# Spreading side work over finer slots in a fused attention and int8 feed-forward kernel, and taking zeroed rows out of its maximum pass

## What was changed

- ScalarE's affine operations (normalising, scaling to int8, subtracting the magic number) now run after single exps of a step, not in one run after its four exps; the second norm and the scaling are placed apart, at steps 21, 25, 29, 33 and 24, 28, 32, 36.
- VectorE's side operations name the slot (the fill of the maximum pass) behind which they run, and several are placed a step earlier.
- GpSimd's rotary steps for the second half of the heads start in step 30 rather than 36, and those of the first half are shifted.
- SyncE's queue is reordered: stack loads stand ahead of the moves of attention output and of the reciprocals.
- The maximum pass reads 96 partitions of the stacks instead of 128, the scores 98 instead of 128. The transfers that zeroed rows 96 and 97 (4 for each group) and the memsets of rows 96 to 127 are gone.

```diff
+LAST_SLOT = 9
 VECTOR_SIDE = {
-    2: [("stats", 0), ("stats", 1), ("stats", 2), ("stats", 3)],
-    3: [("stats", 4), ("stats", 5), ("stats", 6), ("stats", 7)],
-    4: [("aggr", 0), ("aggr", 1)], 5: [("sums", 1)], 6: [("shift", 0)], 10: [("scale", 1)],
-    16: [("add", 0), ("row_stats", 0), ("row_stats", 1)], 17: [("row_aggr", 0)],
-    19: [("shift_rows", 0), ("add", 1), ("row_stats", 2), ("row_stats", 3)], 20: [("row_aggr", 1)],
-    22: [("add", 2), ("row_stats", 4), ("row_stats", 5), ("amax", 0), ("row_scale", 0)],
-    23: [("shift_rows", 1), ("row_aggr", 2)],
-    25: [("add", 3), ("row_stats", 6), ("row_stats", 7), ("amax", 1), ("row_scale", 1)],
-    26: [("shift_rows", 2), ("quantT", 0), ("row_aggr", 3)],
-    28: [("amax", 2), ("row_scale", 2), ("shift_rows", 3)], 29: [("finish", 0), ("sums", 0)],
-    31: [("quantT", 1), ("amax", 3), ("row_scale", 3)], 34: [("scale", 0)], 35: [("finish", 1)],
-    36: [("quantT", 2)], 38: [("finish", 2)], 40: [("quantT", 3)], 42: [("finish", 3)],
+    2: [(0, "stats", 0), (1, "stats", 1), (2, "stats", 2), (2, "stats", 3)],
+    3: [(0, "stats", 4), (0, "stats", 5), (1, "stats", 6), (1, "stats", 7)],
+    4: [(0, "aggr", 0), (1, "aggr", 1)], 5: [(0, "sums", 1)], 6: [(0, "shift", 0)], 11: [(0, "scale", 1)],
+    15: [(LAST_SLOT, "add", 0)],
+    16: [(0, "row_stats", 0), (1, "row_stats", 1), (2, "row_aggr", 0)],
+    18: [(3, "add", 1)],
+    19: [(0, "shift_rows", 0), (0, "row_stats", 2), (1, "row_stats", 3), (2, "row_aggr", 1)],
+    21: [(LAST_SLOT, "add", 2)],
+    22: [(0, "shift_rows", 1), (1, "row_stats", 4), (2, "row_stats", 5), (3, "amax", 0), (4, "row_scale", 0)],
+    23: [(0, "row_aggr", 2)], 24: [(3, "add", 3)],
+    25: [(0, "row_stats", 6), (1, "row_stats", 7), (LAST_SLOT, "quantT", 0)],
+    26: [(0, "amax", 1), (1, "row_scale", 1), (2, "shift_rows", 2), (2, "row_aggr", 3)],
+    28: [(0, "shift_rows", 3), (3, "finish", 0)], 31: [(0, "sums", 0)],
+    30: [(0, "amax", 2), (1, "row_scale", 2), (3, "quantT", 1)],
+    34: [(0, "amax", 3), (1, "row_scale", 3), (3, "finish", 1)],
+    35: [(LAST_SLOT, "quantT", 2)], 37: [(LAST_SLOT, "finish", 2)],
+    39: [(LAST_SLOT, "quantT", 3)], 41: [(LAST_SLOT, "finish", 3)], 45: [(0, "scale", 0)],
 }
...
 SCALAR_SIDE = {
-    7: [("norm", 0), ("norm", 1)], 8: [("norm", 2), ("norm", 3)], 9: [("norm", 4), ("norm", 5)],
-    10: [("norm", 6), ("norm", 7)],
-    21: [("rows", 0)], 24: [("quant", 0), ("rows", 1)], 27: [("quant", 1), ("rows", 2)],
-    30: [("quant", 2), ("rows", 3)], 33: [("quant", 3)],
+    7: [(1, "norm", 0), (2, "norm", 1)], 8: [(1, "norm", 2), (2, "norm", 3)], 9: [(1, "norm", 4), (2, "norm", 5)],
+    10: [(1, "norm", 6), (2, "norm", 7)],
 }
+for j_ in range(4):
+    SCALAR_SIDE[21 + 4 * j_] = [(1, "rows", 2 * j_), (2, "rows", 2 * j_ + 1)]
+    SCALAR_SIDE[24 + 4 * j_] = [(0, "scaled", 2 * j_), (1, "scaled", 2 * j_ + 1), (2, "quant", j_)]
 SCALAR_SIDE = {at(t): x for t, x in SCALAR_SIDE.items()}
-POOL_SIDE = {5: [("power", 0)], 18: [("power2", 0)], 21: [("power2", 1)], 24: [("power2", 2)], 27: [("power2", 3)],
+POOL_SIDE = {5: [("power", 0)], 18: [("power2", 0)], 21: [("power2", 1)], 25: [("power2", 2)], 27: [("power2", 3)],
...
-ROPE_AT = {(0, 1): [0, 2, 1, 2, 1, 3, 3, 2, 3, 3, 2, 2], (0, 2): [2, 2] + [0] * (NC - 2),
-           (1, 3): [3, 2, 2, 1, 3, 3, 3, 2, 3, 2, 3, 1]}
+ROPE_AT = {(0, 1): [0, 0, 2, 2, 2, 3, 2, 3, 2, 3, 2, 3], (0, 2): [2, 2] + [0] * (NC - 2),
+           (1, 2): [0] * 6 + [2, 2, 2, 1, 2, 1], (1, 3): [2, 2, 2, 1, 2, 2, 2, 1, 2, 1, 1, 0]}
...
                         rows = scratch[z][n, part, GH * DK * g:GH * DK * (g + 1), :]
                         sp.dma_start(stack[z][g][DK * j:DK * (j + 1), :, :],
                                      rows.rearrange("(i d) s -> d i s", d=DK)).then_inc(stack_loaded[g], 16)
-                for i in range(GH):
-                    sp.dma_start(stack[0][g][STACK:STACK + 2, i, :], no_max[:, :]).then_inc(stack_loaded[g], 16)
...
@@ -441,13 +446,12 @@
 
                     load_x(b + 1)
                 if body.tail:
-                    store_parts(b, 1, 1, 1)
+                    load_stack(b, 2)
+                    load_stack(b, 3)
                     move_out(b - 1, 3)
                     load_sums(b - 1, 1)
-                    load_stack(b, 2)
+                    load_residual(b - 1)
                     spread_recips(b - 1, 1)
-                    load_residual(b - 1)
-                    load_stack(b, 3)
                 if body.ahead:
                     swap_pairs(b + 1, 0, 0, 0, body.emptied("qk", 0))
                     swap_pairs(b + 1, 0, 0, 1, body.emptied("qk", 1))
@@ -455,36 +459,37 @@
                     swap_pairs(b + 1, 0, 1, 0, body.emptied("qk", 2))
                     store_parts(b + 1, 0, 0, 1)
                     swap_pairs(b + 1, 0, 1, 1, body.emptied("qk", 3))
+                    store_parts(b + 1, 0, 1, 0)
+                    store_parts(b + 1, 0, 1, 1)
+                    load_stack(b + 1, 0)
+                move_out(b, 0, body if body.tail else None)
                 if body.ahead:
-                    store_parts(b + 1, 0, 1, 0)
-                move_out(b, 0, body if body.tail else None)
+                    swap_pairs(b + 1, 1, 0, 0, body.emptied("qk", 4))
                 move_out(b, 1)
                 load_sums(b, 0)
                 if body.ahead:
-                    store_parts(b + 1, 0, 1, 1)
-                    load_stack(b + 1, 0)
-                spread_recips(b, 0)
-                if body.ahead:
+                    swap_pairs(b + 1, 1, 0, 1, body.emptied("qk", 5))
                     load_stack(b + 1, 1)
-                    swap_pairs(b + 1, 1, 0, 0, body.emptied("qk", 4))
-                    swap_pairs(b + 1, 1, 0, 1, body.emptied("qk", 5))
                 if body.tail:
                     store_out(b - 1, 0)
-                move_out(b, 2)
+                if body.ahead:
+                    store_parts(b + 1, 1, 0, 0)
+                    swap_pairs(b + 1, 1, 1, 0, body.emptied("qk", 6))
+                spread_recips(b, 0)
                 if body.tail:
                     store_out(b - 1, 1)
                 if body.ahead:
-                    store_parts(b + 1, 1, 0, 0)
-                    swap_pairs(b + 1, 1, 1, 0, body.emptied("qk", 6))
+                    store_parts(b + 1, 1, 0, 1)
+                    swap_pairs(b + 1, 1, 1, 1, body.emptied("qk", 7))
+                move_out(b, 2)
                 if body.tail:
                     store_out(b - 1, 2)
                 if body.ahead:
-                    store_parts(b + 1, 1, 0, 1)
-                    swap_pairs(b + 1, 1, 1, 1, body.emptied("qk", 7))
+                    store_parts(b + 1, 1, 1, 0)
                 if body.tail:
                     store_out(b - 1, 3)
                 if body.ahead:
-                    store_parts(b + 1, 1, 1, 0)
+                    store_parts(b + 1, 1, 1, 1)
...
-                nc.tensor.matmul(scores[step % RING][:, 0:w], stack[1][g][:, i, P * kb:P * (kb + 1)],
-                                 stack[0][g][:, i, q0:q0 + w], start=True, stop=True).then_inc(scores_ready, 1)
+                nc.tensor.matmul(scores[step % RING][:, 0:w], stack[1][g][0:STACK + 2, i, P * kb:P * (kb + 1)],
+                                 stack[0][g][0:STACK + 2, i, q0:q0 + w], start=True, stop=True)\
+                    .then_inc(scores_ready, 1)
...
-                    pe.wait_ge(stack_loaded[g], 16 * 16 * (b + 1))
+                    pe.wait_ge(stack_loaded[g], 16 * 12 * (b + 1))
...
-                    last = nc.tensor.matmul(bank[:, i, :], stack[0][g][:, h0 + i, P * qb:P * (qb + 1)],
-                                            stack[1][g][:, h0 + i, k0:k0 + kw],
+                    last = nc.tensor.matmul(bank[:, i, :], stack[0][g][0:STACK, h0 + i, P * qb:P * (qb + 1)],
+                                            stack[1][g][0:STACK, h0 + i, k0:k0 + kw],
                                             start=not diagonal and i == 0, stop=True, skip_group_check=True)
...
-            def normalise_rows(n, j):
-
-                act.wait_ge(shift2_ready, 4 * n + j + 1)
-                if positive(5 * (4 * n + j)):
-                    act.wait_ge(rows_step, 5 * (4 * n + j))
-                for s in range(2):
-                    k = 2 * j + s
-                    nc.scalar.activation(xn2[:, s, :], res[:, k, :], ACT.Identity, bias=shift2[:, k:k + 1],
-                                         scale=rstd2[:, k:k + 1]).then_inc(rows_step, 1)
+            def normalise_rows(n, k):
+
+                j, s = divmod(k, 2)
+                if s == 0:
+                    act.wait_ge(shift2_ready, 4 * n + j + 1)
+                    if positive(5 * (4 * n + j)):
+                        act.wait_ge(rows_step, 5 * (4 * n + j))
+                nc.scalar.activation(xn2[:, s, :], res[:, k, :], ACT.Identity, bias=shift2[:, k:k + 1],
+                                     scale=rstd2[:, k:k + 1]).then_inc(rows_step, 1)
+
```

(78 more changed lines are left out.)

## The program it belongs to

```python
def _L0_attn_ref(x, Wq, Wk, Wv, Wo):
    q = _rope(split_heads(x @ Wq.T), pos)
    k = _rope(split_heads(x @ Wk.T), pos)
    v = split_heads(x @ Wv.T)
    score = jnp.where(causal[None], jnp.einsum('bqd,bkd->bqk', q, k), -jnp.inf)
    attn = jax.nn.softmax(score / jnp.sqrt(jnp.float32(D_K)), axis=-1)
    out = jnp.einsum('bqk,bkd->bqd', attn, v)
    ...
    return out @ Wo.T

def _L0_ffn_ref(lhs, rhs):
    lhs_scale = _absmax_scale(lhs, (2,))
    rhs_scale = _absmax_scale(rhs, (0,))
    q_lhs = jnp.clip(jnp.round(lhs / lhs_scale), -INT8_MAX, INT8_MAX).astype(jnp.int8)
    q_rhs = jnp.clip(jnp.round(rhs / rhs_scale), -INT8_MAX, INT8_MAX).astype(jnp.int8)
    acc = jax.lax.dot_general(q_lhs, q_rhs, ...)
    return acc.astype(jnp.float32) * lhs_scale * rhs_scale
...
x = x + _L0_attn_ref(_layernorm(x, axis=-1), L0_attn_Wq, L0_attn_Wk, L0_attn_Wv, L0_attn_Wo)
x = x + _L0_ffn_ref(_layernorm(x, axis=-1), L0_ffn_rhs)
```

## Baseline

| | |
|---|---|
| median of 3 runs | 1539.25 us (1537.88 to 1539.71) |
| profiled execution, its own time | 1541.68 us |
| its span | 1539.2 us |
| TensorE matmuls busy | 1243.8 us (81%) |
| VectorE busy | 997.8 us (65%) |
| ScalarE busy | 894.1 us (58%) |
| GpSimd busy | 795.2 us (52%) |

### Profiler output for the unedited kernel

One profiled execution on the slowest core, in us unless ns is written; L12 is line 12 of the kernel. 1 busy time (PEld: TensorE's weight loads), 2 busy tenths in 40 slices (PEclk: granted clock), 3 DMA queues, 4 the chain that ended last, 5 costly groups with the idle time before them and its releaser, 6 DMA issues.

```text
span 1539.2 us, 30193 instructions
## 1 busy us (share of the span) xinstructions
PE 1243.8 (81%) x7925; PEld 544.5 (35%) x8064; DVE 997.8 (65%) x1960; ACT 894.1 (58%) x1985; POOL 795.2 (52%) x822
## 2 busy tenths in 40 slices
PE   4369998898888888888887988888888988989754
PEld 2123333343433334343333433333343433434212
DVE  6477665767666766767666676576757686677604
ACT  2107665757556675666656575575755666666743
POOL 3682828374561928447291654718375381921212
PEclk9789999999999999999999999999999999999986
DMA  3356273634527164551735346271554527261121
GB/s 129 86 111 94 66 114 94 120 78 79 115 82 140 46 105 103 100 115 51 123 102 103 90 74 120 79 136 52 93 108 96 110 60 130 74 130 16 38 56 50
DMA packets 108310, 141.28 MB, mean 92 GB/s; under 512 B 18160, under 2 KB 70640, under 8 KB 108144
## 3 DMA queue, kind: packets, MB, share of 16 engines
q1 hardware_dynamic: 105072, 138.73, 43.1%
q10 hardware_dynamic: 3072, 0.53, 0.2%
HBM read 78.38 MB, written 34.60 MB: 73 GB/s over the span
## 4 chain that ended last, share of the span: by engine, by line
PE 48%; issue 11%; DVE 11%; ACT 9%; SPq 7%; DMA 6%; POOL 5%; ACTq 2%; DVEq 0%; POOLq 0%
PE o_bank L561 12%; PE scores L544 11%; PE max_bank L579 9%; PE side_bank L598 6%; DVE maxima L834 4%; ACT probs L708 4%; SPq L388 4%; PE side_bank L613 4%; PE side_bank L603 3%; DMA stack_q<-no_max 3%; PE max_bank L576 3%; ACT xn L772 2%; POOL parts L1107 2%; DVE ff_out L948 1%; DVE res L896 1%
## 5 line engine op out<-in xcount | busy, mean ns | idle before, releaser
L834 DVE TENSOR_REDUCE maxima<-max_bank 128x1 f32<-128x512 f32 (+4 forms) x1248 | 759.7, 644 | 455.7 <-PE max_bank L579 398.0
L708 ACT ACTIVATE probs<-scores 128x512 f32<-128x512 f32 (+3 forms) x1536 | 672.9, 492 | 433.5 <-PE scores L544 356.5
L544 PE MATMUL scores<-stack_q,stack_k 128*128 128x512 bf16 (+3 forms) x1460 | 476.7, 332 | 79.7 <-ACT probs L708 58.3
L1132 POOL TENSOR_SCALAR_AFFINE_SELECT probs<-probs 128x512 f32<-128x512 f32 x256 | 165.8, 648 | 555.2 <-ACT probs L708 554.3
L579 PE MATMUL max_bank<-stack_k,stack_q 128*128 128x512 bf16 (+3 forms) x1473 | 437.7, 334 | 8.1 <-DVE maxima L834 5.0
L561 PE MATMUL o_bank<-probs,v_unit 128*32 128x512 f32 (+3 forms) x3072 | 333.3, 507 | 15.8 <-POOL probs L1132 8.3
L544 PEld LDWEIGHTS scores<-stack_q,stack_k 128*128 128x128 bf16 x1536 | 149.5, 99 | 387.5 <-ACT probs L708 254.6
L576 PE MATMUL max_bank<-mask,ident_b 128*128 128x128 bf16 (+2 forms) x736 | 182.8, 248 | 59.7 <-DMA stack_q<-no_max 29.6
L579 PEld LDWEIGHTS max_bank<-stack_k,stack_q 128*128 128x128 bf16 x1536 | 151.6, 100 | 107.9 <-DVE maxima L834 28.7
L576 PEld LDWEIGHTS max_bank<-mask,ident_b 128*128 128x128 bf16 x736 | 72.9, 99 | 143.2 <-DVE maxima L834 75.8
L561 PEld LDWEIGHTS o_bank<-probs,v_unit 128*32 128x32 f32 x3072 | 61.5, 109 | 132.7 <-issue 76.6
(11 more groups left out here) (78 smaller groups left out, 1084.8 us busy)
## 6 DMA issues: line engine op xcount, KB each, us to landing
stack_q<-q_scratch SPq DMA_DIRECT2D x192, 128.0 KB
stack_k<-k_scratch SPq DMA_DIRECT2D x192, 128.0 KB
q_scratch<-parts SPq DMA_DIRECT2D x32, 384.0 KB, 2.6
k_scratch<-parts SPq DMA_DIRECT2D x32, 384.0 KB, 2.5
xt<-x SPq DMA_DIRECT2D x8, 1024.0 KB, 5.8
swapped<-raw_q SPq DMA_DIRECT2D x64, 128.0 KB, 4.9
swapped<-raw_k SPq DMA_DIRECT2D x64, 128.0 KB, 2.2
attn<-o_raw SPq DMA_DIRECT2D x128, 64.0 KB
```

The costliest lines, as they stand in the source:

```text
L544: nc.tensor.matmul(scores[step % RING][:, 0:w], stack[1][g][:, i, P * kb:P * (kb + 1)], stack[0][g][:, i, q0:q0 + w], start=True, stop=Tru ...
L708: nc.scalar.activation(probs[ci % PROB_TILES][:, i, 0:w], scores[step % RING][:, 0:w], ACT.Exp, scale=float(DK) ** -0.5).then_inc(exp_done, 1)
L834: nc.vector.tensor_reduce(maxima[:, part, qb, h0:h0 + heads], bank, AX.X, ALU.max)\
L1132: nc.gpsimd.affine_select(out=block_, in_=block_, compare_op=ALU.is_ge, fill=zero, base=0, pattern=[[0, GH], [1, P]], channel_multiplier=-1)\
```

## Measured

New time over old: 1.0154, so slower.

| | before | after |
|---|---|---|
| median | 1538.57 us | 1562.15 us |
| lowest to highest | 1535.13 to 1539.71 us | 1558.49 to 1563.68 us |
| span of the profiled execution | 1539.2 us | 1559.3 us |
| mean granted clock of TensorE | 0.953 | 0.916 |

The change makes the kernel slower: after stands to before as 1.0154, 95% interval 1.0129 to 1.0178, which is 23.6 us between the medians.

A forecast was written before the change was run, and what follows sets the result against it. TensorE was taken to bound the steady part, with gains only in its gaps: 20 + 2 + 10 + 4 = 36 us, about two thirds kept, 24 us, giving 1515 us, range 1491 to 1540 us.

The forecast's parts named there:

- The exps' wait: TensorE's 58.3 us wait for exps to free a score bank: a third, 20 us, should go by spreading ScalarE's affine operations.
- The opening: First use of a loaded stack, waiting 13.1 us once: without four zeroing transfers the opening shortens by about 2 us.
- The stack loads: The other seven waits for loaded stacks, 16.5 us: loads ahead of output moves, without zeroing, should save 10 us.
- The rival: Delayed exps (0.6 us each), an output move held behind a rotary wait, 2 us lost per sequence: 1555 us; slower, chance 0.13.
- The 96 partitions: Cutting the partitions that the matmuls read was taken as free, since the streamed columns stay the same.
- The side bank's term: VectorE's side work a step earlier frees the side bank sooner: 4 us of the value projections' 12.9 us wait.

## Afterwards

### Why the prediction was wrong

The main cause of the measured outcome is the new order of SyncE's queue, at two places. With one move of output and the head of the sequence put back in their old order, and all else of the change kept, the kernel took 1500.9 us in place of 1562.2 us (1541.1 us before the change). One half is the move of group 0's output behind the rotary parts and a stack load: ScalarE's copy of the output bank waited 63.5 us for it over the span and TensorE 62.4 us for the copy, and putting this move ahead alone gave 31 us. The other is the two stack loads ahead of the last move and the sums at the head of a sequence, worth 28 us alone.

- **The exps' wait: right.** The prediction took 20 us off TensorE's wait for exps; it fell by 22 us, from 58.3 to 36.2 us. It took this as a property of ScalarE's slots. With them alone on the kernel before the wait fell as far and the kernel still took 1584.3 us, with VectorE waiting 48.3 us for rows that ScalarE now made later.
- **The opening: right.** 2 us were forecast from leaving out four zeroing transfers; the last stack load lands 1.9 us earlier, and the first scores start 1.9 us earlier too.
- **The stack loads: the step that failed.** "Stack loads ahead of the moves of output, without their zeroing, should save 10 us" counted only the wait that gets shorter. It did: the seven waits outside the opening, 16.5 us, went altogether. What the loads were put ahead of was priced at nothing in the sum: in one queue, in program order, a move that was ready at 552.15 us (in one of the seven places) stood behind a store that went out only at 556.56, then behind twelve transfers of about 0.47 us each, and was issued from 565.30 on. At the head of a sequence the early loads held back the sums in the same way: with that part put back the loads were waited for again, 28.7 us in all, and the kernel was 28 us faster. Both places together cost 61 us against the 10.
- **The rival named it and priced it at half or less.** The prediction's strongest way to the other side held the very mechanism, a move of output behind a rotary wait, at 2 us a sequence together with delayed exps, 16 us in all. Putting this move ahead alone gave 31 us. That the rival's 1555 us lies near the 1562 us is in part luck: the loads ahead of the sums, which it did not name, cost another 28 us, and gains of 40 us elsewhere hid most of both. The trace has 7.8 to 12.6 us of waiting in each of seven places for the move. What had to be added up, with the durations of one such place after the change: the last rotary operation ends in step 27 and not in step 25 where it is placed, the store and its landing take 3 us, the twelve transfers 5.7 us, the move 3.6 us and its landing 5.4 us. That is 17.7 us, and from there to step 30, in which ScalarE wants the tile, it is about 10 us; the difference is the 8 us that ScalarE waited in this place.
- **The 96 partitions: not free.** "The streamed columns stay the same" is true, and the matmuls got slower all the same, since the granted clock fell. With the partitions alone cut, the kernel before became 0.75% slower, at 0.941 in place of 0.953 of the clock.
- **The rest was forecast too small.** Without the two orders and with 128 partitions the change is worth 47 us (1541.05 to 1493.85 us), where the prediction had a sum of 36 us and kept 24 us of it. The side bank's term was under-sized: the 12.9 us of the value projections' wait went altogether, not 4 us of them. How the 47 us divide among slots, places and what is left of the new order was not measured.

### What to carry to other kernels

When transfers are reordered in a queue that keeps program order, price the ones that are passed, not the ones that pass: for each, take when it becomes ready, what the one in front waits for, and when its buffer is wanted next. A place that is moved on one engine has to be followed on the engine that uses its result, or its wait comes back in another column. An operand cut to fewer partitions saved no matmul time here (386 ns for a score matmul of 512 columns over 128 partitions and over 98) and should be tested on its own, with a look at the granted clock.

### What the runs showed of the hardware

Fewer partitions in the same matmuls lowered the granted clock. In the stretch of the opening where the maximum pass runs nearly alone, the clock was 0.93 with 128 partitions, of which the last 30 hold zeros, and 0.57 with 96, mostly the lower of its two levels (1.2 and 2.4 GHz), though TensorE was busy 21.08 of 25.00 us there against 16.10 us. Five kernels with 96 partitions had 0.50 to 0.57 in this stretch, three with 128 had 0.85 to 0.93. The Trainium skill ("TensorE: Matmul & The Clock Gate", section Part 1) says that the gate goes by "how busy the PE has been recently". This trace does not bear it out by busy time alone: the same matmuls were issued (70 and 71 recorded), they kept TensorE busy for longer, in part because the clock was lower, and the clock stayed low. What the gate counts was not tested further.

The second thing is the start of a turn of the loop. VectorE's gap there is 6.1 to 6.5 us before the change, and with the stack loads issued at that moment, the transfer engines 1.07 busy, it is 7.3 to 10.2 us. With the loads put behind the move of output and the sums it is 5.6 to 6.0 us. Which traffic holds the engines back there was not isolated.
